# A recommender tower in one kernel: gathered steps turned between the picks or beside their own step, and the first chunk cut in two

## The diff under test

Steps 0 to 5 are turned between or right behind parts of the picks, steps 6 and 7 behind the products of steps 0 and 4, and the others just ahead of their own products. The last three pairs of fields are no longer picked as pairs: the last two fields are masked one by one, and `add_up(3)` stands within the last pick. The first chunk of 128 samples becomes two of 64. VectorE spreads 5 of the 8 groups in every step, where it was 6 in the early ones, and ScalarE the other 3. The pieces of `top1` and the splitting of its weights are dealt out anew.

```diff
-EARLY = range(1, 13)
+EARLY = range(1, 8)
+WITH_ACT = 5
-CHUNKS = [range(0, 4), range(4, 8), range(8, 12), range(12, 14), range(14, 15), range(15, 16)]
-GROUPED = [[0], [1], [2], [3, 4, 5]]
-SPLIT = [1, 2]
+CHUNKS = [range(0, 2), range(2, 4), range(4, 8), range(8, 12), range(12, 14), range(14, 15), range(15, 16)]
+GROUPED = [[0, 1], [2], [3], [4, 5, 6]]
+SPLIT = [2, 3]
-        h1_of = [h1p] * (len(CHUNKS) - 1) + [gram[:, STEPS % 2, 0, :]]
+        h1_of = [h1p, h2p] + [h1p] * (len(CHUNKS) - 3) + [gram[:, STEPS % 2, 0, :]]
...
@@ TensorE
+            def mid_part(m, between={}):
...
+                    for stage, *what in between.get(c, []):
+                        stage(*what)
...
-            for pair in range(PICKED // 2):
+            for pair in range(PICKED // 2 - 1):
                 pick_pair(pair)
                 if pair % (PER // 2) == 0 and pair:
                     add_up(2 * pair // PER - 1)
-            turn_step(0)
+                if pair in (5, 7, 9):
+                    turn_step((pair - 5) // 2)
+            turn_step(3)
+            pe.wait_ge(masked_ready, PICKED // 2 - 2)
+            mid_part(1)
+            extra_rows(SMALL + 1)
+            turn_step(4)
+            mid_part(2, between={4: [(add_up, 3)], 8: [(turn_step, 5)]})
+            extra_rows(SMALL + 2)
             add_up(len(BATCHES) - 1)
-            middle = {8: [(turn, 0)], 12: [(turn, 1)], 13: [(top1, 2, 5, 8)], 14: [(turn, 2), (turn_y, 1), (top1, 3, 0, 2)],
-                      15: [(turn, 3), (top1, 4), (top2, 2)]}
-            after = {3: [(top1, 0, 0, 3)], 4: [(top1, 0, 3, 6)], 5: [(top1, 0, 6, 9)], 6: [(top1, 0, 9, 12)],
-                     7: [(top1, 0, 12)], 8: [(top1, 1, 0, 3)], 9: [(top2, 0), (top1, 1, 3, 6)], 10: [(top1, 1, 6, 9)],
-                     11: [(turn_y, 0), (top1, 1, 9)], 12: [(top1, 2, 0, 3), (top2, 1), (top1, 2, 3, 5)],
-                     13: [(top1, 2, 8)], 14: [(top1, 3, 2)],
-                     15: [(turn, 4), (start_with_bias,), (top1, 5), (turn_y, 2), (turn, 5), (top2, 3), (turn_y, 3)]}
+            middle = {2: [(top1, 0, 0, 2)], 3: [(top1, 0, 2, 4)], 4: [(top1, 0, 4, 6)], 5: [(top1, 0, 6, 8)],
+                      6: [(top1, 0, 8)], 8: [(turn, 0), (top1, 1, 8)], 10: [(top2, 0)], 11: [(top1, 2, 9, 12)],
+                      12: [(top1, 3, 3, 6)], 13: [(top1, 3, 8, 11)], 14: [(top1, 4, 4, 8)],
+                      15: [(turn, 4), (top1, 5, 0, 8)]}
+            after = {0: [(turn_step, 6)], 4: [(turn_step, 7)], 6: [(top1, 1, 0, 4)], 7: [(top1, 1, 4, 8)],
+                     8: [(top1, 2, 0, 4), (turn, 1)], 10: [(top1, 2, 4, 9), (turn_y, 0)],
+                     11: [(top1, 2, 12), (turn, 2), (top1, 3, 0, 3)], 12: [(top2, 1), (top1, 3, 6, 8)],
+                     13: [(top1, 3, 11), (turn_y, 1), (top1, 4, 0, 4), (turn, 3)], 14: [(top1, 4, 8), (top2, 2)],
+                     15: [(top1, 5, 8), (start_with_bias,), (top1, 6, 0, 8), (turn, 5), (top1, 6, 8), (turn_y, 2),
+                          (turn, 6), (top2, 3), (turn_y, 3)]}
             for k in range(STEPS):
                 if k and k not in EARLY:
                     turn_step(k)
-                if k + 1 in EARLY:
-                    turn_step(k + 1)
...
@@ ScalarE
             for n in range(SMALL):
+                if n == 19:
+                    place_left(0)
...
             for n in range(SMALL, HOTS):
                 m, c = divmod(n - SMALL, CHUNKS_OF)
+                if n in (26, 30, 42, 54):
+                    place_left([26, 30, 42, 54].index(n) + 1)
...
-                for o in range(lower(k), GROUPS):
+                for o in range(WITH_ACT, GROUPS):
...
-            place_left(0)
+            place_left(5)
...
@@ VectorE
                 if m < 2 and c == 3:
-                    mask(SMALL // 2 - 1 + m)
+                    mask(SMALL - 3 + 2 * m)
+                if m == 2 and c == 3:
+                    mask(SMALL + 1, 1)
...
-            mask(PICKED // 2 - 1)
+            mask(SMALL + 2, 1)
...
-                for o in range(lower(k)):
+                for o in range(WITH_ACT):
```

More of the change, by code:

```diff
@@ L49, with masks_of @@
 BATCHES = [range(g, min(g + PER, PICKED)) for g in range(0, PICKED, PER)]
+MASKS = PICKED // 2 + 1
+def masks_of(last):
+    return MASKS if last == PICKED - 1 else (last + 1) // 2
 LOADS = [range(0, 2), range(2, 6), range(6, 12), range(12, 18), range(18, SMALL)]
@@ L93, in whole_steps @@
     return sum(k not in SPLIT_STEPS for k in range(n))
-def lower(k):
-    return 6 if k in EARLY else 5
 TAB_PARTS = [slice(0, 4), slice(4, 8), slice(8, 12), slice(SMALL, TABS), slice(12, 16), slice(16, 20), slice(20, SMALL)]
@@ L414, in main_part, with extra_rows @@
                                  start=False, stop=g < SHORTS).then_inc(chunk_used, 1)
-            def mid_part(m):
+            def extra_rows(*both):
+                group = (both[0] - SHORTS) // 4
+                pe.wait_ge(onehot_b_ready, group + 1)
+                pe.wait_ge(lo_ready, EXTRA_PART + 1)
+                for part in (hi, lo):
+                    for g in both:
+                        j = (g - SHORTS) % 4
+                        own = slice(QUAD * j, QUAD * (j + 1))
+                        mm = nc.tensor.matmul(pick[:, g % 4, :], part[own, SMALL + group, :], onehot_b[own, group % 2, :],
+                                              start=False, stop=part is lo)
+                        if part is lo:
+                            mm.then_inc(picked, 1)
+            def mid_part(m, between={}):
                 g = SMALL + m
                 for c in range(CHUNKS_OF):
+                    for stage, *what in between.get(c, []):
+                        stage(*what)
                     n = SMALL + m * CHUNKS_OF + c
@@ L438, in pick_pair @@
                     main_part(g)
[L439 to L451, removed]
+                if both[0] >= SHORTS:
+                    extra_rows(*both)
             def add_up(t):
                 n = len(BATCHES[t])
-                pe.wait_ge(masked_ready, (BATCHES[t][-1] + 1) // 2)
+                pe.wait_ge(masked_ready, masks_of(BATCHES[t][-1]))
                 if t >= 3:
@@ L488, in top1 @@
                     pe.wait_ge(z_b, CHUNKS[c][-1] + 1)
-                    if 0 < c < len(CHUNKS) - 1:
+                    if 1 < c < len(CHUNKS) - 1:
                         pe.wait_ge(h1_copied, c)
@@ L645, in one_hot, with place_left @@
                                      bias=1.0, scale=-1.0).then_inc(onehot_act, 1)
+            def place_left(k):
+                act.wait_ge(turned, k + 1)
+                src = tr[:, 0:STEP_ROWS].rearrange("p (b f) -> p b f", f=GATHERED)
+                nc.scalar.copy(xt[:, k, :, PICKED:FIELDS], src).then_inc(xt_ready, 1)
             def place_sums(t):
@@ L686, in _ @@
                     place_sums(2)
[L688 to L692, removed]
             def lay_out(k):
@@ L719, in take @@
                 nc.scalar.copy(split_at(z_hi, k, 1), pairs_of(k, 1)).then_inc(z_hi_ready, 1)
[L721 to L724, removed]
-            place_left(0)
+            after = {1: [(place_left, 6)], 2: [(split_w1, 0)], 3: [(split_w1, 1)], 4: [(split_w1, 2)],
+                     5: [(place_left, 7), (split_w1, 3)], 6: [(copy_h1, 0), (split_w1, 4)], 7: [(split_w1, 5, 6, 7)],
+                     8: [(copy_h1, 1), (split_w1, 8, 9, 10)], 9: [(split_w1, 11, 12)], 11: [(copy_h1, 2)], 13: [(copy_h1, 3)],
+                     14: [(copy_h1, 4)], 15: [(copy_h1, 5), (copy_h1, 6)]}
+            place_left(5)
             place_sums(3)
@@ L735, in _ @@
                 if k + 1 in EARLY:
-                    place_left(k + 1)
                     lay_out(k + 1)
-                for stage, *what in middle.get(k, []):
-                    stage(*what)
                 take(k)
@@ L768, in _, with mask @@
             dve.wait_ge(const_here, 16)
[L770 to L774, removed]
-                else:
[L776 to L780, removed]
+            def mask(first, n=2):
+                if first < SHORTS:
+                    dve.wait_ge(chunk_used, first + n)
+                else:
+                    dve.wait_ge(picked, first + n - SHORTS)
+                if first >= NMK:
+                    dve.wait_ge(summed, first // PER - 1)
+                nc.vector.scalar_tensor_tensor(out=masked[:, first % NMK:first % NMK + n, :], in0=qh[:, 1, first:first + n, :],
+                                               scalar=const[:, C_H:C_H + 1], in1=pick[:, first % 4:first % 4 + n, :],
                                                op0=ALU.is_equal, op1=ALU.mult).then_inc(masked_ready, 1)
@@ L824, in _ @@
                 if g % 2 and g >= 3:
-                    mask(g // 2 - 1)
+                    mask(g - 3)
                 if g in (1, 3, 5, 7, 9, 11):
@@ L908, in take @@
                 rest_of_z.then_inc(z_b, 1)
[L910 to L913, removed]
```

(7 more changed lines are left out.)

## The program it belongs to

```python
e = jnp.stack([tbl_0[ids[:, 0]], ..., tbl_49[ids[:, 49]]], axis=1)   # 512 x 50 x 16
gram = jnp.einsum('bid,bjd->bij', e, e)
z = gram[:, I_IDX, J_IDX]                                            # 1225 pairs
h = jnp.concatenate([z, dense_ctx], axis=1)                          # 512 x 1241
h = jnp.maximum(h @ W_top1 + b_top1, 0.0)                            # 512 wide
h = jnp.maximum(h @ W_top2 + b_top2, 0.0)                            # 256 wide
y = h @ W_top3
```

## The kernel as it stood

| quantity | value |
|---|---|
| median of 3 runs | 162.0 us (159.13 to 162.67) |
| the profiled execution's own time | 160.69 us |
| its span in the profile | 158.8 us |
| mean granted clock of TensorE | 0.968 |
| TensorE busy | 130.8 us (82%) |
| VectorE busy | 92.4 us (58%) |
| ScalarE busy | 72.7 us (46%) |
| GpSimd busy | 99.3 us (63%) |

### Its profile

How to read it: one execution, slowest core, us unless ns; L and a number is a source line. 1 busy time by engine, 2 the same in 40 slices (tenths; PEclk the granted TensorE clock), 3 DMA queues, 4 the chain that set the end, 5 groups by cost and what they waited for, 6 DMA issues and landing times.

```text
span 158.8 us, 4683 instructions
## 1 busy us (share of the span) xinstructions
PE 130.8 (82%) x1964; PEld 82.6 (52%) x1964; DVE 92.4 (58%) x234; ACT 72.7 (46%) x161; POOL 99.3 (63%) x100
## 2 busy tenths in 40 slices
PE   0017898999799998757999999993989999999963
PEld 0013434444476874645455568872868684435531
DVE  3226797789999933977199996551502505040531
ACT  2435859499568823846077962330320305041010
POOL 1777777777877887777777877777777771000000
PEclk9999999999999999985799999999599999999999
DMA  4489999599860000001010000000000010000000
GB/s 92 123 248 366 318 390 337 165 402 420 264 176 8 6 8 6 10 10 11 5 11 10 6 10 12 10 9 7 10 10 6 6 12 2 4 0 4 0 0 1
DMA packets 8934, 13.90 MB, mean 88 GB/s; under 512 B 2897, under 2 KB 5969, under 8 KB 8658
## 3 DMA queue, kind: packets, MB, share of 16 engines
q1 hardware_dynamic: 5122, 12.12, 22.4%
q0 software_dynamic: 3072, 0.79, 4.8%
q10 hardware_dynamic: 720, 0.70, 1.6%
HBM read 13.57 MB, written 0.03 MB: 86 GB/s over the span
## 4 chain that ended last, share of the span: by engine, by line
POOL 51%; PE 27%; issue 15%; DMA 3%; ACT 1%; DVE 1%
POOL emb L335 51%; PE h1p L504 5%; PE h1p L511 3%; PE h1p L512 3%; PE h1p L513 3%; PE h2p L536 2%; PE gram L567 2%; PE h1tp L522 2%; PE gram L504 2%; ACT h L708 1%; DMA emb<-in_table,rows 1%; DMA ids<-in_idx 1%; PE gram L536 1%; PE gram L572 1%; PE h2p L545 1%
## 5 line engine op out<-in xcount | busy, mean ns | idle before, releaser
L335 POOL DMA_INDIRECT emb<-in_table,rows x96 | 99.1, 1032 | 31.9 <-issue 28.9
L847 DVE TENSOR_SCALAR bd<-xt,const 128x200 f32<-128x200 f32 x92 | 24.6, 334 | 25.4 <-ACT xt L692 23.6
L412 PE MATMUL gram<-onehot,hi 128*128 128x512 f32 x23 | 12.5, 545 | 14.0 <-DVE onehot L795 12.3
L504 PE MATMUL h1p<-w,z 128*128 128x512 f32 (+2 forms) x74 | 22.5, 623 | 0.5 <-issue 0.5
L779 DVE SCALAR_TENSOR_TENSOR masked<-z,const,gram 128x1024 f32<-128x1024 uint8 x13 | 16.6, 1278 | 7.7 <-PE gram L448 5.7
L567 PE MATMUL gram<-bd,xt 128*32 128x80 f32 x512 | 17.5, 243 | 2.2 <-DVE bd L847 2.1
L692 ACT COPY xt<-tr 128x96 f32<-128x96 f32 x16 | 3.9, 242 | 31.3 <-PE tr L477 31.3
L412 PEld LDWEIGHTS gram<-onehot,hi 128*128 128x128 f32 x23 | 5.2, 226 | 21.6 <-issue 16.3
L572 PE MATMUL gram<-bd,xt 128*32 128x24 f32 (+1 forms) x512 | 15.8, 191 | 0.6 <-issue 0.6
L572 PEld LDWEIGHTS gram<-bd,xt 128*32 128x32 f32 x512 | 15.1, 113 | 0.8 <-issue 0.7
L567 PEld LDWEIGHTS gram<-bd,xt 128*32 128x32 f32 x512 | 12.7, 114 | 4.8 <-DVE bd L847 3.7
(11 more groups left out here) (88 smaller groups left out, 212.7 us busy)
## 6 DMA issues: line engine op xcount, KB each, us to landing
bd<-in_mids SPq DMA_DIRECT2D x3, 768.0 KB, 7.1
emb<-in_table,rows POOLq DMA_INDIRECT x96, 2.4
z<-scratch SPq DMA_DIRECT2D x2, 768.0 KB, 8.0
w<-in_w SPq DMA_DIRECT2D x1, 1536.0 KB, 11.8
w<-in_w SPq DMA_DIRECT2D x1, 1280.0 KB, 6.9
w<-in_tabs SPq DMA_DIRECT2D x4, 256.0 KB, 6.7
w<-in_w SPq DMA_DIRECT2D x2, 512.0 KB, 4.5
z<-scratch SPq DMA_DIRECT2D x1, 640.0 KB, 9.1
```

The source lines that it names most:

```text
L335: pool.indirect_dma_start(out=emb[:, k, u, h * DIM:(h + 1) * DIM], out_offset=None, in_=table[:, :], in_offset=bass.IndirectOffsetOnAxis(a ...
L412: nc.tensor.matmul(pick[:, g % 4, :], hi[:, g, :], onehot[:, g % NOH, :], start=True, stop=False)
L504: mm = nc.tensor.matmul(h1_of[c][n * w:n * (w + 1), :], z_of(c)[:, k, :], w1[:, k, :], start=k < ways, stop=k + ways >= K1 - spare)
L847: cp = nc.vector.tensor_scalar(bd[:, k % NBD, o, :, :], xt[:, k, :, 0:FIELDS], const[:, C_MASK + o:C_MASK + o + 1], None, ALU.mult)
```

## Forecast, written ahead of the run

TensorE's order of work, gathers close behind, bounds the kernel: last turn 140.3 - 10.1 + 2.6 + 3 = 135.8 us, tail perhaps 1 us shorter, span 153.3 or about 152.5 us. Predicted 155.0 us, between 151.3 and 158.6 us.

## Measured

Run time went up by 2.7%.

The changed kernel took 163.61 us (median of 4 executions, 162.92 to 164.87) beside 161.19 us for the kernel before, run beside it (159.13 to 162.67). The ratio is 1.027, with a 95% interval of 1.021 to 1.034: slower. Forecast was 155.0 us.

What follows compares the result with a forecast made beforehand.

Steps and rivals of the forecast that it cites:

- the gain of 4% that was forecast: Whole kernel: about 152.5 us of span against 158.8 us, a ratio of 0.96, with some later small gaps closed.
- idle gaps of 6.7 us: TensorE idle 2.0, 2.1 and 0.5 us in stretches from 62 to 80 us, and 2.1 us from 104 to 110 us.
- a half clock that costs 3.4 us: Between 62 and 80 us, twelve microseconds run at a granted clock near 0.72, costing about 3.4 us.
- 10.1 us won: Before the last turn: 6.7 us of TensorE gaps and about 3.4 us of clock can be won.
- 5.6 us paid: Before the last turn: 0.7 us for one h1 turn, 1.9 us of second layer moved ahead, 3 us of waits.
- two waits foreseen beside own steps: At steps 9 and 10, too few products between turn and spreads to cover the copy and spreads: 3 us in all.
- The tail: From the last turn to the end: 18.5 us, to lose perhaps 1 us.
- The gathers as a floor: Before the last turn: GpSimd's gathers land near 134 us, so even better order would win little.
- The step that failed: In the picks: six turns moved into or beside them, with no term in the sum for the picks ending later.
- The way that the prediction named as its strongest on the other side: Picks some 5 us later and own-step waits uncovered, another 5 us: 165 us; slower had a chance of 0.05.
- the first half: In the picks: TensorE waits for ScalarE, which places turned steps only at set points, so picks end some 5 us later.
- The second half: In the later steps: waits beside a turn's own step uncovered in most of eight steps, another 5 us.

Runs made afterwards that it cites:

- both edits: Changed kernel with ScalarE's first copy at one-hot 16 and step 9 turned ahead of the third chunk's first products: 157.96 us, 0.991 of the kernel before.

## Looking back

### Why the prediction was wrong

The main cause of the slower time is one short wait of TensorE among the picks, together with more time at the half clock. ScalarE copies the first turned step 6 us after it is ready, because the copy stands behind a batch of sums, a one-hot and a table split; the second turn finds the buffer taken, and TensorE stands idle from 31.1 to 32.3 us. With that copy moved ahead of the sums, and nothing else changed, the kernel took 158.93 us where the changed kernel took 162.58 us and the kernel before 159.11 us on the same chip. With the copy moved behind one more one-hot and one more split, so that the wait was 3.06 us, it took 164.96 us. The wait's own 1.2 us are a third of the 3.65 us. The rest goes with the clock: the median granted clock of the executions is 0.948 with the wait and 0.978 without it.

The wait explains why the kernel became slower, not why the gain of 4% that was forecast is missing. Without the wait it is still within 1% of the kernel before (ratio 0.992, with an interval of 0.986 to 0.999), because the picks stay 2.9 us longer than they were.

Point by point:

- **What held the kernel before.** The prediction said TensorE's order of work in the steps, with the gathers close behind, idle gaps of 6.7 us and a half clock that costs 3.4 us. Those readings stand. The gathers were closer than that sounds: the turn at 110.39 us waited 2.48 us for one of them.
- **What the steps would win.** It reckoned 10.1 us won and 5.6 us paid between the first products and the last turn, 4.5 us net. Measured is 2.0 us in the profiled execution (75.5 to 73.5 us), and nothing in a second one, in which the half clock came at the steps' start and not in the picks (75.6 us). The half clock did not go: in the first of them 3.4 us are left of the 6.8 us near 74 us, which by half the time gives back about 1.7 us of the 3.4 us, an estimate; in the second there are 10.2 us. Of the two waits foreseen beside own steps, 3 us in all, the one at step 9 came, with 1.89 us; step 10 had enough work in between. Turning step 9 ahead brought only 0.6 us by the medians (161.05 beside 161.64 us).
- **The tail.** Foreseen to become about 1 us shorter, it became 1.6 us shorter, and 0.1 us in the second execution, which had 3.4 us of half clock at its end.
- **The gathers as a floor** at 134 us: never reached. The last turn started between 137.6 and 146.8 us in every profiled execution.
- **The step that failed: the picks were taken to end at the same time.** The sum put nothing for six turns moved into or beside them. Measured from a product that both programs share, just ahead of the first of these turns, the steps' products begin after 45.5 us in the profiled execution of the changed kernel, and after 38.1 us in the kernel before. These 7.4 us show as 6.0 us in the starts (70.59 and 64.59 us), because this execution was 1.4 us earlier at that place. Even the 6.0 us are more than the 3.6 us won behind them. The 7.4 us have three parts, read from executions in which one or two of them are missing. With the early copy, so with the turns but without the wait, the way is 41.0 us: 2.9 us for the turns and the new order of the picks. Of them about 1.3 us are the four turns that had not stood ahead of the first products (0.33 us each, by the timeline), 0.8 us the wait for the mask of the last field and 0.2 us a longer wait for the first spreads; the last 0.5 us were not traced. With the wait, and the clock at 1.00 in the picks, it is 42.2 to 42.3 us, so the wait costs 1.3 us. With the wait and 10.2 us of half clock it is 45.5 us, so the half clock costs 3.2 us.
- **The way that the prediction named as its strongest on the other side** was ScalarE placing each turned step "only at a set point between its one-hots", the picks "some 5 us later", and the waits beside their own steps uncovered in most of eight steps, 165 us in all. The wait for ScalarE is there, but at 1.2 us, and the size of the first half comes near only with the half clock and the turns' own work, which it did not name. The second half did not come: one such wait was seen, at step 9. The whole side had a chance of 0.05.

The section "Terms" of the page "TensorE: Matmul & The Clock Gate" of the Trainium skill puts the loss from a half clock at about half of the time spent in it. The trace agrees for single products, which follow each other at 0.43 us in place of 0.23 us (33.65 to 34.08 us in the changed kernel, 22.17 to 22.40 us ahead of it). By that rule 10.2 us at half clock would cost 5.1 us, an estimate; the measured 3.2 us are fewer, in part because the slower products hid a wait for a one-hot of 0.90 us, which the execution at full clock has.

What stays open is why the clock fell. The changed kernel's half clock in the picks showed in two of its three profiled executions, and in none of the two with step 9 ahead, whose picks are the same instructions; in those three executions 10.2 us of half clock came at the steps' start. In the kernel before, a pause of 1.05 us at nearly the same place, without turns, left the clock at 1.00 and the time at 159.84 beside 160.13 us. So neither the pause nor the turns alone were seen to bring it: the turns without the wait left the picks at 1.00 in all three profiled executions. Over all executions a mean granted clock of 0.948 or less came in 9 of 16 of the changed kernel, 3 of 4 with the longer wait, 1 of 10 of the kernel before with a pause, none of 10 with step 9 ahead, none of 28 with the early copy (6 of them with both edits) and none of the 47 of the kernel before that were run beside them. Those means hold the half clock of every stretch, not of the picks alone. Nor is the slowdown the same everywhere: by the medians it was 1.5% in the first measurement (where the ratio with an interval is 1.027), 2.2% in the second and 0.5% in the third, on another chip, where the ratio of 1.003 (0.994 to 1.013) is no slowdown clear of noise.

### What to carry to other kernels

Moving work into a stage that looks full of another engine's time is not free even where the moved work itself is small: look up where the engine that must answer it stands in its own program at that moment, and how long a single buffer stays taken. Here one copy, 0.23 us long and placed three pieces of work too late, cost 3.65 us, more than the rest of the change won, and one line moved it to a stretch where its engine was idle. Put a term in the sum for the stage that receives the work: here it became 2.9 us longer even without that wait. When a trace holds a half clock, read several executions before laying a gain or a loss to it, and do not put all of it in the sum as a gain just because the gap ahead of it goes. To compare two traces, measure from a last instruction that both share, as their starts can differ by more than the effect.

### What the runs showed of the hardware that was not expected

The half clock moves about between executions of one program. The changed kernel, in three profiled executions, had it for 10.2 us from 32.7 us, not at all in the picks but for 10.2 us from 67.6 us, and for 10.2 us from 33.7 us. With identical instructions ahead of step 8, five profiled executions (two with step 9 turned ahead) began their first step's products at 66.28, 68.50, 68.78, 70.59 and 71.66 us.

The start of the kernel varies too. The section Part 1 of the page "TensorE: Matmul & The Clock Gate" of the Trainium skill tells that one kernel's count of slow products at its start varies from run to run; here that holds too, for the products of L416 take 0.77 us at 18.84 us in one execution of the changed kernel, and 0.47 us at 19.21 us in another. In all eleven profiled executions the last shared product ahead of the first turn begins between 24.10 and 26.53 us. The granted clock does not show this: from 11.40 us on the products follow each other at 0.43 us (11.96 to 12.39 us), as at the half clock later, while the stretch from 10 to 15 us reads 1.00.
